# Last stage: the loop over sixteen token blocks written out on four engines

## The edit

The generator `items` becomes `written_out`: its loop is a loop of the program text, so that all 64 items stand one after the other in the instructions of TensorE, VectorE, ScalarE and GpSimd, and every wait in them is on a constant. Some counts on semaphores that nobody waits for (`turns_seen`, `x1_seen`, `exp_seen`, `hn_seen`, `scores_seen`, `stats_seen`) are left out. SyncE is not touched.

```diff
@@ -364,14 +358,15 @@
-        def items(engine):
+        def written_out():
 
             yield 0, 0, True
-            with engine.Fori(0, NWIN - 1) as i:
+            for i in range(NWIN - 1):
                 for k in range(1, ITEMS + 1):
                     yield i, k, True
             for k in range(1, ITEMS):
                 yield NWIN - 1, k, k < ITEMS - 1
...
@@ -813,7 +808,7 @@
-            for i, k, more in items(nc.gpsimd):
+            for i, k, more in written_out():
...
@@ -1030,7 +1025,7 @@
-            for i, k, more in items(nc.scalar):
+            for i, k, more in written_out():
...
@@ -1255,7 +1250,6 @@
                     dve.wait_ge(mask_set, i + (k // ITEMS + 1))
-                nc.vector.sem_inc(scores_seen, 1)
...
@@ -1302,7 +1296,6 @@
                 dve.wait_ge(norm_step, at(i, k, 1, 2))
-                nc.vector.sem_inc(stats_seen, 1)
...
@@ -1373,7 +1366,7 @@
-            for i, k, more in items(nc.vector):
+            for i, k, more in written_out():
...
@@ -1599,13 +1592,11 @@
                 pe.wait_ge(k_turned, at(i, k))
-                nc.tensor.sem_inc(turns_seen, 1)
...
                         pe.wait_ge(q_turned, at(i, k, j // 2 + 1, 2))
-                        nc.tensor.sem_inc(turns_seen, 1)
...
@@ -1634,7 +1625,6 @@
                 pe.wait_ge(exp_done, at(i, k, n + 1, 2))
-                nc.tensor.sem_inc(exp_seen, 1)
...
@@ -1684,7 +1674,6 @@
                 pe.wait_ge(x1_ready, at(i, k))
-                nc.tensor.sem_inc(x1_seen, 1)
...
@@ -1692,7 +1681,6 @@
                 pe.wait_ge(hn_ready, at(i, k))
-                nc.tensor.sem_inc(hn_seen, 1)
...
@@ -1750,7 +1738,7 @@
-            for i, k, more in items(nc.tensor):
+            for i, k, more in written_out():
```

More of the change, by code:

```diff
@@ L282, in build @@
         qkT_done = sem("qkT_done")
-        turns_seen = sem("turns_seen")
-        x1_seen = sem("x1_seen")
         qT_kept = sem("qT_kept")
@@ L288, in build @@
         scores_done = sem("scores_done")
-        scores_seen = sem("scores_seen")
-        stats_seen = sem("stats_seen")
         peaks_done = sem("peaks_done")
         exp_done = sem("exp_done")
-        exp_seen = sem("exp_seen")
         rows_added = sem("rows_added")
@@ L309, in build @@
         hn_ready = sem("hn_ready")
-        hn_seen = sem("hn_seen")
         hnT_done = sem("hnT_done")
```

## The program it belongs to

```python
def reference(...):
    x = L0_attn_x                                  # (2, 2048, 256)
    xn = _layernorm(x, axis=-1)
    s = _L0_attn_ref(xn, ...)                      # 16 heads, all tokens
    g = _silu(_L0_ffn_ref(xn, ...))                # two layers of the following
    return x + s * g

def _layer(x, wqkv, qs, ksc, wo, lg, lb, w1, b1, w2, b2):
    q, k, v = jnp.split(shift_token(x) @ wqkv, 3, axis=-1)    # to 8 heads of 64
    q, k = rotary_xpos(l2norm(q) * qs, l2norm(k) * ksc)
    x = x + local_attention(q, k, v) @ wo          # windows of 128, one back
    h = layernorm(shift_token(x)) * lg + lb
    a, g = jnp.split(h @ w1 + b1, 2, axis=-1)
    return x + (a * jax.nn.gelu(g, approximate=False)) @ w2 + b2
```

## Where the time went without the edit

| | |
|---|---|
| time, median of 3 runs | 3029.04 us (3026.17 to 3032.94) |
| the profiled execution | 3017.29 us |
| its span in the profile | 3015.5 us |
| TensorE matmuls busy | 2933.3 us (97%) |
| TensorE weight loads busy | 1934.0 us (64%) |
| VectorE busy | 2325.8 us (77%) |
| ScalarE busy | 2270.7 us (75%) |
| GpSimd busy | 1109.1 us (37%) |
| granted TensorE clock, mean | 0.986 of full speed |

### Its profile

One profiled execution on the slowest core, in us unless ns is written; L12 is line 12 of the kernel. 1 busy time (PEld: TensorE's weight loads), 2 busy tenths in 40 slices (PEclk: granted clock), 3 DMA queues, 4 the chain that ended last, 5 costly groups with the idle time before them and its releaser, 6 DMA issues.

```text
span 3015.5 us, 110749 instructions
## 1 busy us (share of the span) xinstructions
PE 2933.3 (97%) x44672; PEld 1934.0 (64%) x44672; DVE 2325.8 (77%) x4219; ACT 2270.7 (75%) x4379; POOL 1109.1 (37%) x1835
## 2 busy tenths in 40 slices
PE   8999999999999999999999999999999999999998
PEld 5455555555555555555477777777777777777776
DVE  8888888888888888888666676666766667666675
ACT  4599999999999999999865666555656566655564
POOL 5311112211111111111245554555545555455554
PEclk9899999999999999999999999999999999999999
DMA  7631111111111111111111110111101111011110
GB/s 232 203 114 40 45 48 48 48 39 50 48 48 38 48 48 48 40 45 48 61 34 38 44 45 27 34 34 44 43 24 35 38 44 44 26 34 35 44 43 6
DMA packets 157367, 154.78 MB, mean 51 GB/s; under 512 B 17794, under 2 KB 130946, under 8 KB 156930
## 3 DMA queue, kind: packets, MB, share of 16 engines
q1 hardware_dynamic: 156930, 148.15, 15.4%
HBM read 89.37 MB, written 58.72 MB: 49 GB/s over the span
## 4 chain that ended last, share of the span: by engine, by line
PE 91%; DVE 3%; ACT 3%; issue 3%; SPq 0%; DMA 0%; POOL 0%; ACTq 0%; POOLq 0%; DVEq 0%
PE banks L1558 26%; PE banks L1494 15%; PE banks L1456 15%; PE banks L1511 15%; PE banks L1573 5%; PE banks L1627 4%; PE banks L1666 4%; PE banks L1592 3%; PE banks L1643 3%; PE banks L1653 1%; ACT masked L978 1%; PE banks L1481 1%; DVE xn L1095 1%; ACT pT L1014 1%; ACT L978 1%
## 5 line engine op out<-in xcount | busy, mean ns | idle before, releaser
L1151 DVE TENSOR_REDUCE pair_max<-banks 128x1 f32<-128x1024 f32 x1024 | 1219.9, 1222 | 145.7 <-PE banks L1456 115.7
L919 ACT ACTIVATE probs<-banks 128x512 f32<-128x512 f32 x2048 | 1158.6, 598 | 64.6 <-PE banks L1494 4.4
L1494 PE MATMUL banks<-q_aug,k_aug 98*32 98x512 bf16 x8192 | 1142.9, 381 | 0.8 <-ACT probs L919 0.4
L1456 PE MATMUL banks<-k_aug,q_aug 96*32 96x512 bf16 x8192 | 819.2, 383 | 5.3 <-ACT v_all L886 3.3
L1511 PE MATMUL banks<-probs,v_cur 128*32 128x256 f32 x8192 | 796.5, 379 | 0.2
L1494 PEld LDWEIGHTS banks<-q_aug,k_aug 98*32 98x32 bf16 x8192 | 391.1, 95 | 197.2 <-ACT probs L919 5.7
L1511 PEld LDWEIGHTS banks<-probs,v_cur 128*32 128x32 f32 x8192 | 366.5, 111 | 166.4 <-ACT acc_sb L900 0.7
L648 POOL TENSOR_SCALAR row_max<-pair_max 128x1 f32<-128x1 f32 x508 | 131.3, 280 | 887.9 <-DVE pair_max L1151 887.9
L1456 PEld LDWEIGHTS banks<-k_aug,q_aug 96*32 96x32 bf16 x8192 | 309.9, 97 | 218.0 <-DVE pair_max L1151 11.6
L1558 PE MATMUL banks<-hnT,w_sb 128*64 128x128 f32 (+1 forms) x5632 | 322.9, 274 | 0.9 <-ACT hnT L1002 0.9
L1558 PEld LDWEIGHTS banks<-hnT,w_sb 128*64 128x64 f32 (+1 forms) x5632 | 307.4, 136 | 25.1 <-ACT hnT L1002 25.1
(11 more groups left out here) (144 smaller groups left out, 4055.5 us busy)
## 6 DMA issues: line engine op xcount, KB each, us to landing
acc_scratch<-acc_sb SPq DMA_DIRECT2D x128, 256.0 KB, 2.4
heads_win<-acc_scratch SPq DMA_DIRECT2D x512, 64.0 KB
q_aug<-q_parts SPq DMA_DIRECT2D x192, 64.0 KB, 2.2
k_aug<-k_parts SPq DMA_DIRECT2D x192, 64.0 KB, 2.2
q_parts<-parts SPq DMA_DIRECT2D x16, 384.0 KB, 3.1
k_parts<-parts SPq DMA_DIRECT2D x16, 384.0 KB, 4.0
x_in<-in_x SPq DMA_DIRECT2D x10, 512.0 KB, 4.7
xT_scratch<-xnT SPq DMA_DIRECT2D x8, 512.0 KB, 5.1
```

What stands on the lines that cost most here:

```text
L919: nc.scalar.activation(probs[:, step % PRING, :], banks[:, ring(h, use), :], ACT.Exp, scale=SCALE).then_inc(prob_ready, 1)
L1151: nc.vector.tensor_reduce(pair_max[:, group % 2, q, half:half + 1], banks[:, 4 + 2 * (t % 2):6 + 2 * (t % 2), :], AX.XY, ALU.max).then_inc ...
L1456: last = nc.tensor.matmul(banks[m:m + CT, 4 + t % 4, :], q_aug[0:TERM_ROWS, b, q * P + m:q * P + m + CT], k_aug[0:TERM_ROWS, b, kq * BANK: ...
L1494: last = nc.tensor.matmul(banks[m:m + CT, ring(h, use), :], k_aug[0:AUG, b, kb * P + m:kb * P + m + CT], q_aug[0:AUG, b, qc * CHUNK:(qc + ...
```

## Expected

TensorE was taken to set the time from about 1,500 us on; 14 loop turns at 4.81 us (3.0 us standing, about 1.8 us slow restart) would remove 67 us, giving 2962 us, 8 times in 10 between 2950 and 2980 us.

## Timing with the edit

The edit saved 2.7% of the run time.

With the blocks written out the kernel takes 2947.36 us (2945.19 to 2948.08), against 3028.05 us (3026.17 to 3032.94) before: a ratio of 0.973, 95% interval 0.9713 to 0.9747, a gain of 80.7 us. The predicted 2962 us and its whole range (2950 to 2980 us) lie above the median. The profiled execution of the changed kernel took 2948.08 us, its span is 2946.3 us.

The account below looks back on a forecast made before the run.

Parts of the forecast that it names:

- the main cause: TensorE's loop turn, from about 1,500 us on: 14 turns at 4.81 us each, 67 us removed by writing out.
- the slow matmuls behind each stop: First TensorE matmuls after each loop turn: slow restart of about 1.8 us, four 512-column projections taking 3.78 against 1.98 us.
- the counts on semaphores: Removing these and the register waits adds little: TensorE's rows between turns have no idle time for them to fill.
- the loop's own jump: TensorE between passes: 14 stops on "issue", 42.0 us in all, owed to no other engine but to the loop turning back.
- The forecast of 67 us: Gain over TensorE's 14 loop turns, all on the path that sets the end: 3.0 us standing, about 1.8 us restart each.
- The other engines: Loop jumps of VectorE, ScalarE and GpSimd fall in slack; SyncE keeps its loop but only issues transfers ahead.
- The way to the other side: Longer straight program feeds TensorE slowly: 60 items lose some 1.5 us each, giving back 90 us, about 3052 us; slower 0.03.
- the end of the loop: Four consecutive items without a turn, two last in the loop and two behind it, take 89.66 us against 94.47 us per pass.

## Review

### Why the prediction had the main cause right and its sum too small

**The cause.** The prediction was 2962 us, between 2950 and 2980 us; the kernel took 2947.36 us. Two terms of its sum failed: the slow matmuls behind each stop were sized too small, and the counts on semaphores were put at next to nothing. The main cause was the one forecast. The kernel gained 80.7 us (3028.05 to 2947.36 us) because TensorE, which sets the time of the last stage, no longer goes round a hardware loop. At each of 14 turns it stood still for 3.0 us, and behind the stop its clock mostly ran at half, so that the next matmuls took longer. With TensorE alone written out, the kernel took 2953.91 us, 74.0 us less than the 3027.93 us of before; with the other three engines written out and TensorE left in its loop it took 3027.16 us, and all 14 stops, 42.4 us, were still in the trace.

**What the stop is.** The prediction called it the loop's own jump, since TensorE waits there for no other engine and 15 passes have 14 turns. That held: the stops stay with TensorE's loop and go with it. The label "issue" alone did not show it: a 3.0 us wait at the start of the last stage also stands under "issue" in the kernel before, and in the kernel after, where no count stands between the wait and the matmul, the same wait is put down to GpSimd. The run with TensorE left in its loop and the other engines written out shows it. The Trainium skill, page "Runtime: NRT & Kernel Launch", section "Instruction fetch mechanics", says that a taken branch to instructions that are not at hand makes the engine wait until they are fetched. The stops of 2.6 to 3.4 us agree with it, and so do the DMA rows: at each of 28 stops in two executions of the kernel before a transfer of instructions, some 16 KB, starts between 0.5 us before the stop and 1.0 us into it. That TensorE stands still for this transfer, and how the 3 us divide, no run here shows. The page "Advanced Engine Details and Errata" of the Trainium skill, section "Control Flow Timing", gives some 108 ns for a compare-and-branch; the turn of this loop, 3.0 us, is far more, and the measurement decides.

**The slow matmuls behind the stop: right in kind, too small in size.** The prediction took 1.8 us a turn, from nine passes of the one profiled execution, in which the clock fell behind seven of nine turns; a usual execution paid 2.3 us a turn. That execution, 3017.29 us, was a quick one: 19 executions of the kernel before had a median of 3027.93 us, from 3013.90 to 3035.07 us. In a second profiled execution, of 3027.65 us, the stops came to 42.3 us, as in the first (42.0 us), but the clock fell to half behind all 14 turns and not behind 10; the longer matmuls then cost 32.5 us instead of 22.8 us. So a usual execution paid 42.3 + 32.5 = 74.8 us for the turns, within 1 us of the 74.0 us that TensorE's writing out alone gave back. The forecast of 67 us was short by 7 us here. The table before showed a hint: the profiled execution lay 9 us below the lowest of the three timed ones.

**The counts on semaphores: wrong.** The prediction held that the removed counts are worth little, as there is no idle time for them to fill. With only the counts put back, the changed kernel took 2957.13 us, 9.8 us more. The trace shows them not as idle time but inside the busy time: the sixteen transposes of queries and keys took 1.00 us with them and 0.91 us without. A busy row of TensorE is no proof that its matmuls come as closely as they can.

**The other engines: right that nothing is gained.** Their loop turns fall in slack; with them still in loops and TensorE written out, TensorE had 1368.99 of 1369.00 us busy. Writing them out too cost about 3 us (2953.91 against 2957.13 us, both with the counts), which the prediction did not have and whose cause is not shown.

**The way to the other side did not come.** The prediction feared that a straight program sixteen times as long would feed TensorE more slowly. It is about eight times as long, 64 items where the loop's program had eight (one, a body of four, three), and TensorE was busy in all of 1363.00 us of it. A pass took 89.35 us, where the end of the loop had shown 89.66 us in advance.

**The sum.** 74.0 us (TensorE's loop) - 3.2 us (the other engines written out) + 9.8 us (the counts) = 80.6 us, the measured 80.7 us. These steps lead from one kernel to the other, so they must add up; what the counts cost with the other engines in their loops was not measured. The forecast had 67 us for the first, nothing for the second, and next to nothing for the third.

### What to carry to other kernels

Look at the engine that sets the time for stops on "issue" that recur once a pass, and price them with what follows: here 3.0 us of standing drew another 2.3 us of slower matmuls behind it in a usual execution. Write out the loop of that engine first; those of engines with slack brought nothing here. Before a forecast is taken from one profiled execution, compare its own time with the timed median: if it lies outside the timed runs, as 3017.29 us did outside 3026.17 to 3032.94 us, some price in it may not be the usual one.

### What the runs showed of the hardware

- The same 3 us stop does not always cost the same: behind it the clock fell 10 times of 14 in one execution and 14 of 14 in another, 9.7 us of the 10.4 us between the two. The spread of the kernel before over 21 us goes with the clock (3013.90 us at a mean granted clock of 0.987 of full speed, 3035.07 us at 0.979); written out, four runs lie within 2.9 us, all at 0.994.
- With stops added between long stretches of dense matmuls, those of 1.3 to 1.5 us, seven of seven, left the clock at 2.4 GHz; those of 6.2 to 6.4 us, seven of seven, brought it to 1.2 GHz for a while. A stop of 3.02 us on GpSimd, in straight code, was followed by a granted 0.50 in one kernel and 1.00 in another; two stops of 1.49 and 1.26 us with 0.71 us of matmuls between them were followed by 0.50. The Trainium skill, page "TensorE: Matmul & The Clock Gate", section "Loop structure matters more than you think", ties the clock to how closely the loop nest keeps matmuls together, and these runs agree: a granted 0.60 in the 5 us behind a long stop, 1.00 behind a short one.
- A semaphore count on TensorE that nobody waits for is not always free: the three before and between sixteen small transposes cost 0.09 us, without showing as idle time; the one before four transposes, which took 0.34 us with and without it, cost nothing that shows.
- At each of 28 turns of TensorE's loop a transfer of instructions, some 16 KB, starts between 0.5 us before the stop of 2.6 to 3.4 us and 1.0 us into it.
